# Reordered chunk borders in two feed-forward layers, and a memory attention whose inner loop is written out

### What does this kernel compute?

```python
# block 1: memory attention, 16 heads of 128, segments of 64 rows, one after the other
sigma_q = elu(qq) + 1.0; sigma_k = elu(kk) + 1.0
att_dot = softmax(causal(qq @ kk.T / scale)) @ vv
att_mem = sigma_q @ mem / (sigma_q @ z)
delta = vv - sigma_k @ mem / (sigma_k @ z)
mem_new = mem + sigma_k.T @ delta            # z_new = z + sum of sigma_k
out = (beta * att_mem + (1.0 - beta) * att_dot) @ Wo
# block 2: feed-forward
x = x + layernorm((silu(n @ w_gate.T) * (n @ w_up.T)) @ w_down.T)     # n = layernorm(x)
# block 3: causal softmax attention, 16 heads of 16: qkv = layernorm(x) @ w_qkv.T + b_qkv, out = att @ w_out.T + b_out
# block 4: feed-forward, as block 2, with weights (w - 128) * scale
```

### What does the change do?

In the memory stage the loop over the middle quads is written out. `turn_sigma` of the next pair stands ahead of the ODD update, which has a second buffer for `sigma_k`; the scores stand behind that update. The turned probabilities go to the PSUM place of y instead of that of the turned keys, so y is copied out ahead of them. The ODD subtraction is cut by couple of heads instead of by half, and the EVEN retrieval waits for each couple by itself.

In both feed-forward layers VectorE merges the down sum in one go at j = 1. In the front stage the k and v projections of chunk n stand on both sides of the down product with j = 0 of chunk n + 2, instead of at the end of chunk n + 1; those of the third chunk stand behind the last down product. In the back stage the output projection for the next chunk stands ahead of the down product with j = 0 instead of behind it, its operand is turned one block earlier, and VectorE reads its result one block earlier.

Left out below: the second `sigma_k` buffer in the calls, the order of DMA issues in the front stage (loads of y and x stand earlier, and the first stacks are loaded after the first chunk's parts are stored), and the moves of `split` on ScalarE and of `out_3` and `values` on VectorE that go with the new places.

```diff
--- before.py
+++ after.py
...
@@ -345,7 +345,7 @@
         probs = m.sb("probs", [P, COUPLES, 2, SEG])
         row_max, neg_max, row_sum, inv_sum = (m.sb(n, [P, G]) for n in ("row_max", "neg_max", "row_sum", "inv_sum"))
         probs_t = m.sb("probs_t", [P, COUPLES, 2, SEG])
-        sigma_k = m.sb("sigma_k", [P, 2, COUPLES, DH])
+        sigma_k = [m.sb(f"sigma_k{b}", [P, 2, COUPLES, DH]) for b in range(2)]
         inv_den = m.sb("inv_den", [P, 2, 3])
         neg_delta = m.sb("neg_delta", [P, COUPLES, DH + 1])
         from_memory, weighted_memory, att = (m.sb(n, [P, 2, COUPLES, DH]) for n in ("from_memory", "weighted_memory", "att"))
@@ -355,6 +355,7 @@
         proj_ps = m.ps("proj_ps", [P, 2, W])
         scores_y_ps = m.ps("scores_y_ps", [P, 2, D])
         scores_ps, y_ps = scores_y_ps[:, 0, :], scores_y_ps[:, 1, :]
+        probs_turn_ps = y_ps.rearrange("p (i c) -> p i c", c=P)
         rows_ps = m.ps("rows_ps", [P, 2, 512])
         update_ps, out_ps = (rows_ps[:, :, 0:COUPLES * n].rearrange("p x (i d) -> p x i d", d=n) for n in (DH + 1, DH))
         turn_ps = m.ps("turn_ps", [P, G, P])
...
@@ -432,7 +433,7 @@
                     for p in range(2):
                         pair(Pair(g, i, b, p, kind))
             def middle(g):
-                with eng.Fori(1, QUADS - 1) as i:
+                for i in range(1, QUADS - 1):
                     body(g, i, "middle")
             body(0, 0, "first")
             for g in range(GROUPS - 1):
@@ -601,11 +602,10 @@
                                                  start=(k == 0 and i == 0), stop=(k == KD - 1 and i == 2))
                 last.then_inc(projected.sem, 1)
 
-            def score(n, h, b, p, y_before=None):
+            def score(n, h, b, p):
                 if p == 0:
                     raw_copied.wait(pe, h)
-                if y_before is not None:
-                    y_copied.wait(pe, y_before)
+                probs_t_ready.wait_before(pe, n)
                 masked.wait_before(pe, n)
                 for i in range(COUPLES):
                     for seg in (EVEN, ODD):
@@ -617,9 +617,8 @@
 
             def turn_sigma(n, h, b, p):
 
-                if p == 0:
-                    sigma_ready.wait(pe, h)
-                probs_t_ready.wait_before(pe, n)
+                sigma_ready.wait(pe, h, 2 * p + 1)
+                att_lo_ready.wait_before(pe, n, 2)
                 for seg in (EVEN, ODD):
                     for i in range(COUPLES):
                         keys = sigma_kt[b][:, i, p, 2 * seg:2 * seg + 2, :].rearrange("p a c -> p (a c)")
@@ -628,29 +627,29 @@
 
             def retrieve(x, seg):
                 if seg == EVEN:
-                    memory_ready.wait_before(pe, x.n)
                     from_memory_ready.wait_before(pe, x.n)
                 else:
                     memory_ready.wait(pe, x.n, 1)
                 for i in range(COUPLES):
+                    if seg == EVEN:
+                        memory_ready.wait_before(pe, x.n, COUPLES - i)
                     for a in range(2):
                         pe.matmul(read_of(query_read(BLOCK[seg][a], i))[HALF_ROWS[a], :], sigma_q[x.b][:, i, a, x.p, seg, :],
                                   memory[:, a, i, :], start=True, stop=True)
-                for i in range(COUPLES):
                     for rows in range(2):
                         a = HOME[seg][rows]
                         last = pe.matmul(read_of(key_read(i))[HALF_ROWS[rows], :], sigma_kt[x.b][:, i, x.p, PLACE[a][seg], :],
                                          memory[:, a, i, :], start=True, stop=True)
                 last.then_inc(retrieved.sem, 1)
 
-            def update(n, seg):
+            def update(n, seg, slot):
                 if seg == EVEN:
                     sigma_k_ready.wait(pe, n)
                     att_ready.wait_before(pe, n)
                 delta_ready.wait(pe, n, seg + 1)
                 for i in range(COUPLES):
                     for half, rows in enumerate(HALF_ROWS):
-                        last = pe.matmul(update_ps[:, half, i, :], sigma_k[rows, seg, i, :], neg_delta[rows, i, :], start=True, stop=True)
+                        last = pe.matmul(update_ps[:, half, i, :], sigma_k[slot % 2][rows, seg, i, :], neg_delta[rows, i, :], start=True, stop=True)
                 last.then_inc(updated.sem, 1)
 
             def turn_att(n):
...
@@ -717,14 +716,16 @@
                     project_out(x.q - 1, range(0, HEADS))
                 next_unit(2)
                 probs_ready.wait(pe, x.n)
-                att_lo_ready.wait_before(pe, x.n)
+                if x.slot == 0 and not x.first:
+                    y_copied.wait(pe, x.q - 1)
                 for i in range(COUPLES):
-                    mm = pe.transpose(turn_ps[:, i, :], probs[:, i, :, :].rearrange("p b c -> p (b c)"), core.ident[:])
+                    mm = pe.transpose(probs_turn_ps[:, i, :], probs[:, i, :, :].rearrange("p b c -> p (b c)"), core.ident[:])
                 mm.then_inc(probs_turned.sem, 1)
-                update(x.n, ODD)
                 if x.has_next_pair:
                     turn_sigma(x.n + 1, x.next_h, x.next_b, 1 - x.p)
-                    score(x.n + 1, x.next_h, x.next_b, 1 - x.p, x.q - 1 if x.slot == 0 and not x.first else None)
+                update(x.n, ODD, x.slot)
+                if x.has_next_pair:
+                    score(x.n + 1, x.next_h, x.next_b, 1 - x.p)
 
             pairs(pe, pair)
             memory_ready.wait(pe, LAST_N)
...
@@ -824,12 +825,11 @@
                 next_unit(1)
                 if x.before_switch:
                     split_weights(x.g + 1, 1)
-                probs_turned.wait(act, x.n)
-                act.activation(probs_t[:].rearrange("p i b c -> p (i b c)"), turn_ps[:, 0:COUPLES, :].rearrange("p a b -> p (a b)"),
-                               ACT.Copy).then_inc(probs_t_ready.sem, 1)
-                read_memory(x.n)
                 if x.slot == 0 and not x.first:
                     copy_y(x.q - 1)
+                probs_turned.wait(act, x.n)
+                act.activation(probs_t[:].rearrange("p i b c -> p (i b c)"), y_ps, ACT.Copy).then_inc(probs_t_ready.sem, 1)
+                read_memory(x.n)
                 next_unit(2)
                 if x.before_switch:
                     split_weights(x.g + 1, 2)
@@ -891,14 +891,13 @@
             def update(x, seg):
                 updated.wait(dve, x.n, seg + 1)
                 if seg == ODD and x.group_ends:
-                    reset_memory().then_inc(memory_ready.sem, 1)
+                    reset_memory().then_inc(memory_ready.sem, COUPLES)
                 elif seg == EVEN:
                     dve.tensor_tensor(memory[:], memory[:], update_ps, ALU.subtract).then_inc(memory_ready.sem, 1)
                 else:
-                    for half in range(2):
-                        a = HOME[seg][half]
-                        last = dve.tensor_tensor(memory[:, a], memory[:, a], update_ps[:, half], ALU.subtract)
-                    last.then_inc(memory_ready.sem, 1)
+                    for i in range(COUPLES):
+                        dve.tensor_tensor(memory[:, :, i], memory[:, :, i], update_ps[:, 1::-1, i],
+                                          ALU.subtract).then_inc(memory_ready.sem, 1)
 
             def score_max(n):
                 scored.wait(dve, n)
@@ -1309,9 +1308,10 @@
 
         turns = []
         for n in range(CHUNKS):
-            turns += [("ffn", n, j) for j in range(FB - 1)] + ([("q", n - 1, 0)] if n else [])
-            turns += [("ffn", n, FB - 1)] + ([("k", n - 1, 0), ("v", n - 1, 0)] if n else [])
-        turns += [(kind, CHUNKS - 1, 0) for kind in "qkv"]
+            turns += [("ffn", n, j) for j in range(LAG + 1)] + ([("k", n - 2, 0), ("v", n - 2, 0)] if n > 1 else [])
+            turns += [("ffn", n, j) for j in range(LAG + 1, FB - 1)] + ([("q", n - 1, 0)] if n else [])
+            turns += [("ffn", n, FB - 1)]
+        turns += [(kind, CHUNKS - 2, 0) for kind in "kv"] + [(kind, CHUNKS - 1, 0) for kind in "qkv"]
         ffn = Ffn(m, weights, xt, turns)
         turned = Turned(m, core)
 
...
@@ -1409,10 +1413,14 @@
                 pe.wait_ge(turned.lo_ready, KD * (use("in", n) + 1))
                 for j in range(FB):
                     ffn.gate_up(pe, n, j)
+                    if j == LAG and n > 1:
+                        project(n - 2, "k")
                     if j >= LAG:
                         ffn.down(pe, n, j - LAG)
                     elif n > 0:
                         ffn.down(pe, n - 1, FB + j - LAG)
+                    if j == LAG and n > 1:
+                        project(n - 2, "v")
                     if j == 4 and n > 0:
                         turn("next", n - 1)
                     if j == 6:
@@ -1420,11 +1428,10 @@
                             project(n - 1, "q")
                         if n + 1 < CHUNKS:
                             turn("in", n + 1)
-                if n > 0:
```

(57 more changed lines are left out.)

### What does the profiler show before the change?

How to read it: one execution, slowest core, us unless ns; L and a number is a source line. 1 busy time by engine, 2 the same in 40 slices (tenths; PEclk the granted TensorE clock), 3 DMA queues, 4 the chain that set the end, 5 groups by cost and what they waited for, 6 DMA issues and landing times. The chain is left out here.

```text
span 1763.4 us, 40246 instructions
## 1 busy us (share of the span) xinstructions
PE 1572.6 (89%) x14992; PEld 1178.8 (67%) x14992; DVE 1021.2 (58%) x2188; ACT 1069.2 (61%) x2624; POOL 519.3 (29%) x945
## 2 busy tenths in 40 slices
PE   2899999999999999998399995699899999989886
PEld 2788888888888888887378784343333333438775
DVE  5555566556555566555245534767778888624442
ACT  2766677667766777766244432156767778874332
POOL 2232333333333333232353220132222411134222
PEclk9999999999999999999699996568989999999998
DMA  6100001000100000000502144402120000000000
GB/s 227 46 5 4 1 14 41 5 3 10 43 5 4 4 10 5 5 3 5 173 1 79 66 152 164 151 2 61 50 61 2 2 2 1 2 10 1 13 13 24
DMA packets 47900, 64.86 MB, mean 37 GB/s; under 512 B 6240, under 2 KB 29568, under 8 KB 47232
## 3 DMA queue, kind: packets, MB, share of 16 engines
q1 hardware_dynamic: 39648, 51.20, 8.7%
q10 hardware_dynamic: 8096, 11.54, 2.1%
HBM read 41.47 MB, written 20.99 MB: 35 GB/s over the span
## 5 line engine op out<-in xcount | busy, mean ns | idle before, releaser
L2020 ACT ACTIVATE att_probs<-att_keyed_ps 128x512 f32<-128x512 f32 (+3 forms) x640 | 306.5, 532 | 139.3 <-PE att_keyed_ps L1921 124.3
L2029 DVE TENSOR_REDUCE att_maxima<-att_rows_ps 128x2 f32<-128x1024 f32 (+3 forms) x320 | 334.5, 1063 | 86.0 <-PE att_rows_ps L1906 45.9
L1940 PE MATMUL att_out_ps<-att_probs,values_v_ones 128*32 128x256 f32 (+1 forms) x2304 | 186.0, 396 | 3.5 <-ACT att_out_t L2003 3.1
L534 POOL TENSOR_TENSOR mem_v_rest<-mem_v,mem_beta_rest 128x512 f32<-128x512 f32 x64 | 82.0, 1282 | 303.4 <-DVE mem_probs L917 286.1
L559 POOL TENSOR_TENSOR mem_weighted_memory<-mem_from_memory,mem_beta 128x512 f32<-128x512 f32 x64 | 81.6, 1275 | 235.6 <-ACT mem_from_memory L776 235.6
L900 DVE TENSOR_TENSOR mem_memory<-mem_memory,mem_rows_ps 128x258 f32<-128x258 f32 x120 | 45.4, 420 | 144.5 <-PE mem_rows_ps L653 144.5
L828 ACT ACTIVATE mem_probs_t<-mem_turn_ps 128x256 f32<-128x256 f32 x64 | 24.4, 382 | 156.9 <-PE mem_turn_ps L722 156.9
L1940 PEld LDWEIGHTS att_out_ps<-att_probs,values_v_ones 128*32 128x32 f32 x2304 | 47.0, 111 | 77.7 <-ACT att_probs L2020 47.8
L896 DVE TENSOR_TENSOR mem_memory<-mem_memory,mem_rows_ps 128x516 f32<-128x516 f32 x64 | 44.3, 692 | 92.5 <-PE mem_rows_ps L653 92.5
L653 PE MATMUL mem_rows_ps<-mem_neg_delta,mem_sigma_k 64*128 64x129 f32 x1024 | 91.6, 297 | 3.0 <-DVE mem_att L924 1.9
L816 ACT ACTIVATE mem_probs<-mem_probs,mem_neg_max 128x64 f32<-128x64 f32 x256 | 86.0, 337 | 2.1
(11 more groups left out here) (329 smaller groups left out, 4665.9 us busy)
## 6 DMA issues: line engine op xcount, KB each, us to landing
q_parts<-front_parts SPq DMA_DIRECT2D x24, 256.0 KB
stacks_k_rest<-k_parts SPq DMA_DIRECT2D x24, 256.0 KB, 9.5
k_parts<-front_parts SPq DMA_DIRECT2D x18, 256.0 KB
stacks_q_odd<-q_parts ACTq DMA_DIRECT2D x16, 256.0 KB, 4.7
in_x<-L_attn_x SPq DMA_DIRECT2D x4, 512.0 KB, 5.6
raw_k<-L_attn_Wk SPq DMA_DIRECT2D x4, 512.0 KB, 4.5
raw_q<-L_attn_Wq SPq DMA_DIRECT2D x4, 512.0 KB, 5.3
raw_v<-L_attn_Wv SPq DMA_DIRECT2D x4, 512.0 KB, 6.3
```

The costliest lines, as they stand in the source:

```text
L534: pool.tensor_tensor(v_rest[b][:, p], v[b][:, p], beta_rest[:], ALU.mult).then_inc(v_rest_ready.sem, 1)
L1940: last = pe.matmul(out_ps[2 * HD * i:2 * HD * (i + 1), low:high], v_ones.weights(kb, side * PAIRS1 + 2 * g + hp), probs[:, s % 3, hp, side ...
L2020: act.activation(probs[:, s % 3, i // SIDES, i % SIDES, off:CHUNK], keyed_ps[:, (G * s + i) % 3, off:CHUNK], ACT.Exp, scale=HD ** -0.5).th ...
L2029: dve.reduce_max(maxima[:, :, hp, r, kc], rows_ps[:, place_of["rows", 2 * t + hp] % 2, :, 0:width], AX_X).then_inc(rows_read, 1)
```

### How fast was the old version?

| what | value |
|---|---|
| time, median of 3 | 1773.41 us (1770.62 to 1774.63) |
| the profiled execution's own time | 1765.06 us |
| its span | 1763.4 us |
| memory stage, 74 to 790 us: TensorE busy | 701.6 of 716.0 us |
| 790 to 1125 us (front stage and the start of block 3's attention): TensorE busy | 263.64 of 335.00 us |
| 1480 to 1764 us (end of block 3's attention, back stage): TensorE busy | 245.27 of 284.00 us |
| ODD subtraction from the memory, VectorE (128x258) | 420 ns, x120 |
| update matmuls for one segment, TensorE, x8 | 0.72 us |
| 16 score matmuls, from their start to that of the retrieval behind them | 218.83 to 219.34 us |

### What was expected?

TensorE was taken to bound the memory stage and both feed-forward layers. Gains of 4 + 14 + 4 + 2 + 5 = 29 us, taken as 28, gave 1745 us, with 1733 to 1760 as the range.

### Faster or slower?

Faster: a run takes 2.9% less time than it did.

The changed kernel takes 1721.32 us, the median of 4 executions (1716.31 to 1724.05); the kernel before takes 1773.2 us. The ratio is 0.9706, with a 95% interval of 0.9681 to 0.9731, so the change is worth 52 us. The forecast was 28 us, with 1733 to 1760 us as its range.

What follows compares the result with a forecast made beforehand.

Steps and rivals of the forecast that it cites:

- 25 us for the two layers: Both feed-forward layers: 14 us at borders, 4 us output projection, 2 us smaller waits, 5 us moved k and v projections.
- the memory stage, 4 us forecast: Memory stage: about 10 us of TensorE waits go, 6 us are charged for the closer retrieval, net -4 us.
- 10 us for the wait for the copy of y and for the loop: Memory stage: TensorE's 8.3 us wait for the copy of y and 2.1 us at "issue" go, about 10 us.
- The charge of 6 us: Memory stage: only the scores separate odd update and next retrieval; 0.1 us lost in each of 64 pairs, 6 us.
- the 2.1 us in which TensorE stood at "issue": Memory stage: TensorE's wait where the next retrieval starts, ascribed to the loop's edges; 2.1 us go without the loop.
- 2 us for smaller waits at the old place of k and v: Feed-forward layers: smaller waits where the k and v projections stood before give 2 us.
- the borders' own terms: Six feed-forward borders: projections fill four waits, earlier merge shortens two; 4 x 3.1 + 2 x 0.8 = 14 us.
- The 4 us for the output projection's waits: Back layer: the output projection is read sooner, so most of the 4.5 us wait goes, 4 us.
- the moved projections: Front stage: third chunk's k and v move into the 22.2 us tail wait; 5.6 us of TensorE work leave the path.
- The forecast's 0.4 us for VectorE's share: Front stage's tail: VectorE's share of the moved k and v projections may hold up the normalised-tile chain by 0.4 us.
- The other side: Memory stage: nearer retrieval and displaced VectorE order cost 0.6 us a pair, 32 us more, about 1777 us; slower given 0.04.

### Why was the forecast too small?

The direction was right; the sum was 28 us where 52 us were measured (48.8 us between the profiled spans). The main cause of the measured gain is that TensorE no longer stands still at the chunk borders of both feed-forward layers, where it waited for VectorE to merge the down sum: with the clock that these waits cost and with projections moved into another wait, the two layers are 33.2 us shorter (199.0 to 183.6 and 184.5 to 166.7 us). The memory stage is 15.8 us shorter. The rest is unchanged to 0.2 us; for block 3's attention that is chance, as it took 480.1 to 515.8 us in other executions. The forecast had 25 us for the two layers and 4 us for the memory stage. Most of the missing 20 us come from two terms, one mis-sized and one left out, and one small term did not come at all.

**Mis-sized: the memory stage, 4 us forecast, 15.8 us measured.** The forecast was 10 us for the wait for the copy of y and for the loop, less 6 us for a retrieval that follows VectorE's update more closely. With the old memory stage put back into the changed kernel, the stage ended 17.3 us later. From the first pair of segments to the last (turned probabilities to turned probabilities) it is 765.4 to 765.8 us in three kernels with the old stage and 748.3 to 748.6 us in three with the new one, the two profiled kernels 17.1 us apart; behind the last pair the way to the front stage took 27.4 us instead of 25.8, a spread that kernels with the same instructions there show too. The forecast had two errors:

- The charge of 6 us, 0.1 us in each of 64 pairs, was wrong as a net cost. The wait is real: the scores' slot (from their first matmul to the first of the next step) grew from 0.55 to 0.70 us in an ordinary pair, and with a retrieval that waits for both couples' subtractions TensorE waits 20.2 us in 60 places and the stage is 17.9 us longer. But the forecast took only the step that became longer. From the turned probabilities to the next retrieval an ordinary pair took 0.31 + 0.65 + 0.58 + 0.55 = 2.09 us before (turned probabilities, update, turned keys, scores) and takes 0.22 + 0.53 + 0.65 + 0.70 = 2.10 us after (turned probabilities, turned keys, update, scores). The other steps gave back what the scores took. In a pair that waited for the copy of y it was, outside the loop, 0.31 + 0.65 + 1.20 + 0.51 = 2.67 us, and is now 2.09 us: 0.58 us, or 8.7 us over the 15 such pairs.
- The loop was priced at the 2.1 us in which TensorE stood at "issue". It cost more. The two loop quads of the four groups together took 13.9 us longer before than they do now; 4.6 us of that are the wait for y in their eight pairs with one, which leaves 9.2 us for the loop in the old order. That is read from the rows; no run takes the loop alone out of the old order. With the loop alone put back into the new order the memory stage ended 4.4 us later: 0.3 to 0.4 us at each of four back edges in a wait for VectorE, the rest above all in projections of 1.69 to 1.91 us instead of 1.61. The row of waits holds only idle time; matmuls that come a little more slowly count as busy. Why they do stays open.

8.7 and 9.2 us, less 1.4 us by which the waits for the low part of v grew (3.3 to 4.7 us), make 16.5 of the 17.1 us.

**Left out: the clock behind the waits, about 9 us.** The forecast priced a wait at its own length. Before, five of the six waits for the down sum (3.0 to 3.2 us each) were met, at their end or within 2 us of it, by 3.4 or 6.8 us in which TensorE was granted 0.50 of its clock (1.2 of 2.4 GHz) while it was fully busy: 10.2 us in each layer, 20.5 us in all. After the change the clock is 1.00 over the same part of both layers. With twelve matmuls of no use put into each of those waits in the kernel before, and nothing freed sooner, the clock stayed at 1.00, the way from one border to the next was 1.5 us shorter where one stretch of 3.4 us had been, and the two layers took 195.4 and 180.2 us, 7.9 us less. By that price 20.5 us are 9 us. The time of that whole kernel, 0.9969 of before with an interval of 0.9937 to 1.0, fits this but does not show it by itself. The gain is not certain in size: the same two layers in the changed kernel with its old memory stage had one stretch of 3.4 us each, and took 1.6 and 0.7 us more. The Trainium skill, "TensorE: Matmul & The Clock Gate", section "HAM oscillation — how this bites in real kernels", puts the price of time at the lower clock at half its length. The 1.5 us measured for 3.4 us are a little less. By this price of the Trainium skill the forecast for the borders would have been 10 us larger, an estimate.

**Did not come: 2 us for smaller waits at the old place of k and v.** The front stage's two waits of 1.0 us of a gate product for VectorE's hidden product are the same 2.0 us in both kernels.

**Right: the borders' own terms.** The forecast had 14 us for the six waits for the down sum; 9.1 + 9.6 - 2.4 - 2.4 = 13.9 us went. At the first border of the front stage the wait fell from 3.04 to 2.35 us, for a forecast 0.8. The 4 us for the output projection's waits in the back stage were 4.5 us, and 1.1 us more went where its operand was late. With VectorE's early merge alone, and the projections where they had been, the two layers gained 6.3 and 6.6 us; with the projections alone they gained 11.4 and 16.9 us. The filler is the larger part, and the early merge matters where there is none.

**Right: the moved projections.** The k and v projections of the third chunk left the path: the tail behind the last down product is 31.6 us long against 31.4, though it has 5.5 us more of TensorE work in it (1029.26 to 1034.75 us), and TensorE's idle time before the last turned tile fell from 9.57 to 3.78 us. The forecast's 0.4 us for VectorE's share of that work can't be told from the 0.2 us by which the tail grew.

The layers then add up so. The front stage: 6.7 us of waits, 5.5 us of moved work and 4.5 us of clock, less a new wait of 0.7 us for GpSimd's low part and 0.5 us for a start at half speed that was 1.0 us longer, make 15.5 us, for 15.4 measured. The back stage: 12.8 us of waits and 4.5 us of clock, less 1.1 us for a start at half speed that was 2.5 us longer, make 16.2 us, for 17.8 measured; 1.6 us stay unassigned. No run takes the new order of transfers in the front stage by itself, so its part isn't known apart.

**The other side did not come.** The forecast's danger was a memory stage that costs 0.6 us a pair instead of 0.1. Even a retrieval that waits for whole subtractions costs 0.3 us in a pair, half of that; but that eats the whole gain of the stage, and the cut by couples is what averts it.

### What carries over to other kernels?

Price a wait of TensorE by its length plus what the clock does behind it: look at the granted clock in the few microseconds after each wait, not only at its mean over the stage. Idle rows don't show what a loop costs: compare the same steps inside and outside it. When steps are put in a new order, add up the whole sequence between two fixed points, before and after, instead of charging the one step that gets tighter. Where a producer is to be followed closely, let the consumer wait for it piece by piece in the order in which it works.

### What did the runs show of the hardware?

Short waits on an otherwise busy TensorE cost clock often, but not always. Over all profiled executions, waits of 3.0 to 3.2 us at a border were met by a half-speed stretch in 6 of 8 cases, those of 2.3 to 2.4 us in 5 of 12, two of about 1.5 us and ten of less than 0.5 us in none. The stretch began from 0.7 us before to 1.4 us after the end of the wait, and lasted 3.4 or 6.8 us. The changed kernel's own two waits of 2.4 us had none in its profile; with its retrieval waiting for both couples, both had one.

Block 3's attention, whose instructions no kernel here changes, took from 480.1 to 515.8 us in the profiled executions, and the difference is clock. The same stage in the changed kernel and in the one with the early merge alone:

```profile
1060.70:1547.90 487.20, 439.38 (x4216) 188.81 (x4216) 362.04 (x431) 325.48 (x677) 112.99 (x306) 0.89 0.12 38
...
1071.10:1583.30 512.20, 468.27 (x4216) 198.44 (x4216) 363.44 (x431) 325.69 (x677) 112.75 (x306) 0.82 0.11 36
```

With 4216 matmuls in both, TensorE is busy 439.38 us at a clock of 0.89 and 468.27 us at 0.82, and the stage is 25 us longer. That is larger than most of the effects studied here, which is why the medians of the experiments had to be read together with the stages.
